# Gelu, tanh and gate products kept in PSUM, and the layers of a four-block kernel in a new order

## What was changed

- The second feed-forward's gelu is written back into its ring bank. High part, square, low part and sum are all read from there, and a bank is reused once all of them have read it. The gate's tanh likewise stays in its front bank.
- The sum of g starts with a copy by ScalarE. The square of chunk 0 goes straight into its sum, and in blocks 1 and 3 the last square is added by TensorE in the totals. There are five square buffers for three.
- The order is now: first layers of blocks 0 and 1, second of block 0, first of 2 and 3, then the second layers of blocks 1, 2 and 3 as one stream of 24 chunks.
- The x0 transposes and gates of block 1 lie in the opening. 16 matmuls whose result is unused stand there in place of 43, and the 15 of the last block are gone.
- The negated means and the variances with epsilon are computed by GpSimd in place of VectorE, and so are several small scales. GpSimd's and VectorE's shares of the split of W1 are cut otherwise. ScalarE (Sign, then Relu) computes which ternary weights lie below the threshold, in place of GpSimd and VectorE.
- The centred result and the final product stay in PSUM in blocks 1 to 3. Block 2's results and totals use other banks than before, and W_proj is loaded in two halves.

```diff
...
-SQ = 3
-WARM_START, WARM_X0, WARM_PARTS, WARM_RET, WARM_SUMS, WARM_XHAT, WARM_LAST, WARM_X2 = 11, 9, 5, 7, 2, 2, 12, 3
+SQ = 5
+WARM_START, WARM_X0, WARM_PARTS, WARM_RET, WARM_SUMS, WARM_XHAT = 1, 1, 1, 2, 1, 2
...
+            def add_square(b, c):
+                pool.wait_ge(squared, nth(b, FC, c + 1))
+                if c > 1:
+                    pool.wait_ge(sq_added, sq_count(b, c - 1))
+                total = g_sum[b % 2][:, 1]
+                pool.tensor_tensor(total, total, square[:, square_home(b, c)], ALU.add).then_inc(sq_added, 1)
...
+            def first_layers():
+                hidden_normalised(1)
+                next_x(2)
+                first_bias(1)
+                inverse_root("z", 0)
+                pick_rows()
+                x2_out(0)
+                residual(1)
+                hidden_normalised(2)
+                next_x(3)
+                for c in range(1, FC):
+                    add_square(0, c)
+                x1_out(1)
+                first_bias(2)
+                residual(2)
+                x2_out(1)
+                first_bias(3)
+                hidden_normalised(3)
+                gate_roots(0)
+                add_row(0)
+                add_row(1)
+                x1_out(2)
+                residual(3)
+                x2_out(2)
+                add_row(2)
+            def second_layers():
+                z_normalised(LAST)
+                add_square(1, 1)
+                z_multiplied(LAST)
+                for c in range(2, squares_added(1) + 1):
+                    add_square(1, c)
+                z_to_x1(LAST)
+                gate_roots(1)
+                x2_out(LAST)
+                for c in range(1, FC):
+                    add_square(2, c)
+                for c in range(1, squares_added(LAST) + 1):
+                    add_square(LAST, c)
+                    if c == 1:
+                        gate_roots(2)
+                add_row(LAST)
+                gate_roots(LAST)
...
-                    act.activation(tanh[:, m], front[m][:], ACT.Tanh, bias=bret_half[:, m:m + 1],
+                    act.activation(front[m][:], front[m][:], ACT.Tanh, bias=bret_half[:, m:m + 1],
...
             def gelu_second(b, c):
+                g = ring[c % NG]
                 act.wait_ge(up2, nth(b, FC, c + 1))
-                if b == LAST:
-                    act.wait_ge(g_added, nth(b - 1, FC - 1, max(c, 1)))
-                    act.wait_ge(g2_lo, nth(b - 1, FC, c + 1))
-                act.activation(g2[:, c], ring[c % NG][:], ACT.Gelu, scale=1.0 / NORM_SCALE).then_inc(gelu2, 1)
+                act.activation(g[:], g[:], ACT.Gelu, scale=1.0 / NORM_SCALE).then_inc(gelu2, 1)
             def squares(b, c):
-                if c >= SQ:
-                    act.wait_ge(sq_added, nth(b, FC - 1, max(c - SQ, 1)))
-                elif b == LAST:
-                    act.wait_ge(sq_added, nth(b - 1, FC - 1, FC - 1))
-                act.activation(square[:, c % SQ], g2[:, c], ACT.Square).then_inc(squared, 1)
-            def product_out(b):
-                act.wait_ge(y_stored[b % 2], 2 * 16 * (b // 2))
-                act.wait_ge(down2, nth(b, 1, 1))
-                for j in range(2):
-                    act.activation(y[:, b % 2, 2 * j:2 * j + 2].rearrange("p t d -> p (t d)"),
-                                   acc[j][:].rearrange("p t d -> p (t d)"), ACT.Copy).then_inc(moved, 1)
+                if c == 0:
+                    dst = g_sum[b % 2][:, 1]
+                    if b >= 2:
+                        act.wait_ge(sq_totals, nth(b - 2, 1, 1))
+                else:
+                    dst = square[:, square_home(b, c)]
+                    if nth(b, FC - 1, c) > SQ:
+                        last, c_last = divmod(nth(b, FC - 1, c - 1) - SQ, FC - 1)
+                        if c_last + 1 <= squares_added(last):
+                            act.wait_ge(sq_added, sq_count(last, c_last + 1))
+                        else:
+                            act.wait_ge(sq_totals, nth(last, 1, 1))
+                act.activation(dst, ring[c % NG][:], ACT.Square).then_inc(squared, 1)
...
+            def start_sum(b):
+                if b >= 2:
+                    act.wait_ge(g_totals, nth(b - 2, 1, 1))
+                act.activation(g_sum[b % 2][:, 0], ring[0][:], ACT.Copy).then_inc(g_started, 1)
...
+            def second(b, c):
+                gelu_second(b, c)
+                if b == 0 and c == 0:
+                    act.wait_ge(scales_done, 5)
+                act.wait_ge(gelu2, nth(b, FC, c + 1))
+                act.activation(g2T_hi[:, c], ring[c % NG][:], ACT.Copy, scale=gate_col[:, c:c + 1])\
+                    .then_inc(g2_hi, 1)
+                if b + 1 == LAST and c == X2T_SECOND_AT[b]:
+                    high_parts(LAST, x2T[LAST % 2][0], x2_transposed, x2_hi, transposed_to(True))
+                squares(b, c)
+                if c == 0:
+                    start_sum(b)
+            def second_layers():
+                for b in TAIL:
+                    for c in range(FC):
+                        second(b, c)
+                        if b == 1 and c == X2T_SECOND_AT[b]:
+                            high_parts(b + 1, x2T[(b + 1) % 2][0], x2_transposed, x2_hi)
...
-                last.then_inc(mv_done[n], 1)
-                dve.wait_ge(mv_done[n], nth(b, 1, 1))
-                dve.tensor_scalar(neg_mean[n][:], mv[n][:, :, 0], -1.0, None, ALU.mult)
-                dve.tensor_scalar(var_eps[n][:], mv[n][:, :, 1], var_scale, eps, ALU.mult, ALU.add)\
-                    .then_inc(st_ready[n], 1)
+                last.then_inc(st_ready[n], 1)
...
+                for t in range(TILES):
+                    product = acc_of(b)[t // 2][:, t % 2]
+                    last = dve.scalar_tensor_tensor(y[:, 0, t] if b == 0 else product, cs_row[:],
+                                                    neg_mean_g[:, t:t + 1], product, ALU.mult, ALU.add)
+                last.then_inc(centred, 1)
...
             def add_gates(b, c):
-                add_chunk(dve, b, 0, c, g2, FC, gelu2, g_added)
+                if c == 1:
+                    dve.wait_ge(g_started, nth(b, 1, 1))
+                else:
+                    dve.wait_ge(g_added, nth(b, FC - 1, c - 1))
+                dve.wait_ge(squared, nth(b, FC, c + 1))
+                total = g_sum[b % 2][:, 0]
+                dve.tensor_tensor(total, ring[c % NG][:], total, ALU.add).then_inc(g_added, 1)
             def low_gates(b, c):
-                dve.wait_ge(g2_hi, nth(b, FC, c + 1))
-                dve.scalar_tensor_tensor(g2T_lo[:, c], g2[:, c], gate_col[:, c:c + 1],
+                if c == 0:
+                    dve.wait_ge(g_started, nth(b, 1, 1))
+                else:
+                    dve.wait_ge(squared, nth(b, FC, c + 1))
+                dve.scalar_tensor_tensor(g2T_lo[:, c], ring[c % NG][:], gate_col[:, c:c + 1],
                                          g2T_hi[:, c], ALU.mult, ALU.subtract).then_inc(g2_lo, 1)
...
+            def gates_read(b, c):
+                if c == 0:
+                    pe.wait_ge(g_started, nth(b, 1, 1))
+                else:
+                    pe.wait_ge(g_added, nth(b, FC - 1, c))
+                pe.wait_ge(squared, nth(b, FC, c + 1))
+                pe.wait_ge(g2_lo, nth(b, FC, c + 1))
...
             def up_second(b, c):
                 if c >= NG:
-                    pe.wait_ge(gelu2, nth(b, FC, c - NG + 1))
-                elif b == LAST:
-                    pe.wait_ge(gelu2, nth(b - 1, FC, FC + c - NG + 1))
+                    gates_read(b, c - NG)
+                elif b > 1:
+                    gates_read(b - 1, c + NG)
                 if b == 0 and c == 0:
                     pe.wait_ge(ternary_done, 4)
                 products(ring[c % NG][:], [
...
+            def second_layers():
+                chunks = [(b, c) for b in TAIL for c in range(FC)]
+                for n in range(EARLY, len(chunks) + LAG2):
+                    if n >= LAG2:
+                        done, c_done = chunks[n - LAG2]
+                    if n < len(chunks) and chunks[n][1] > 0:
+                        up_second(*chunks[n])
+                    if n >= LAG2 and c_done == 0 and done > 1:
+                        pe.wait_ge(g_means, nth(done - 1, 2, 2))
+                        totals(done - 1, 1)
+                    if n >= LAG2:
+                        if c_done == 0:
+                            if done == 1:
+                                pe.wait_ge(z_ready, nth(LAST, 2, 2))
+                        if c_done == FC - 1:
+                            if done == LAST:
+                                pe.wait_ge(y_ready, nth(LAST - 1, TILES, 2))
+                                totals(LAST, 1)
+                            totals(done, 0)
+                        down_second(done, c_done)
+                    if n < len(chunks):
+                        b, c = chunks[n]
+                        if c == 0:
```

(130 more changed lines are left out.)

655 lines of the change are left out of this document (299 added, 356 removed).

## What the kernel has to compute

```python
def ln(x, s=1, b=0): return (x - mean(x)) * rsqrt(var(x) + 1e-5) * s + b
x0 = ln_plain(x)                                   # (16, 1024, 256)
sig = sigmoid(x0 @ W_ret + b_ret)
ret[t] = 0.5 * sig[t] + 0.5 * ret[t - 1]           # over the sequence
h = ln(x0 + ret, ln1_scale, ln1_bias)
z = h + gelu_tanh(h @ W1 + b1) @ W2 + b2           # 256 -> 1024 -> 256
x1 = x + ln(z, ln2_scale, ln2_bias)
x2 = ln_plain(x1)
g = gelu_exact(x2 @ ternary(W_fc).T)               # 256 -> 1024
out = x1 + ln(g, ln_w, ln_b) @ ternary(W_proj).T   # 1024 -> 256
# ternary(W) = sign(W) where |W| > 0.5 * mean|W|, else 0
```

## Baseline

| what | value |
|---|---|
| time, median of 3 runs | 261.29 us (260.85 to 265.53) |
| the profiled execution, its slowest core's span | 259.6 us (cores 255.1 to 259.6) |
| mean granted TensorE clock, median of die 0 / die 1 | 0.932 / 0.866 |
| TensorE busy | 229.5 us (88%) |
| VectorE busy | 215.3 us (83%) |
| ScalarE busy | 140.8 us (54%) |
| GpSimd busy | 158.4 us (61%) |
| chain that ended last | TensorE 43%, VectorE 38% of the span |

### Its profile

The page is one execution under the profiler, slowest core; times in us unless marked ns, Lnnn a source line. Parts: engine busy times, 40 slices in busy tenths (PEclk is TensorE's granted clock), DMA queues, the critical chain, the costliest instruction groups (busy, mean ns, idle before and its releaser), DMA issues.

```text
span 259.6 us, 3594 instructions; the slowest of 8 cores (255.1 to 259.6 us)
## 1 busy us (share of the span) xinstructions
PE 229.5 (88%) x1310; PEld 145.9 (56%) x1310; DVE 215.3 (83%) x438; ACT 140.8 (54%) x218; POOL 158.4 (61%) x137
## 2 busy tenths in 40 slices
PE   7698999999899999989999999889999967598190
PEld 2255646566465777655656766555776434475180
DVE  5379898999989873999786699997648999989954
ACT  2279676440384454983842748856474928189000
POOL 4205999509680893583999964748670766339602
PEclk9798678888888888888888888889999979799855
DMA  5997020000200000000000011000002000000012
GB/s 131 293 296 220 16 81 0 4 0 0 83 1 0 1 3 0 0 0 3 0 0 3 0 42 43 0 0 0 3 1 81 3 0 0 0 4 0 18 62 81
DMA packets 7537, 9.54 MB, mean 37 GB/s; under 512 B 480, under 2 KB 6880, under 8 KB 7520
## 3 DMA queue, kind: packets, MB, share of 16 engines
q1 hardware_dynamic: 7376, 9.31, 11.8%
q10 hardware_dynamic: 144, 0.02, 0.0%
HBM read 7.22 MB, written 2.10 MB: 36 GB/s over the span
## 4 chain that ended last, share of the span: by engine, by line
PE 43%; DVE 38%; issue 7%; ACT 5%; DMA 2%; POOL 2%; SPq 0%; DVEq 0%; POOLq 0%; ACTq 0%
PE acc L1032 16%; PE ring L1032 15%; DVE g_sum L248 9%; DVE g2T_lo L847 4%; DVE y L839 4%; PE front L1106 3%; PE front L1014 3%; DVE ret L782 2%; DMA wret_raw<-L_attn_W_ret_dram 2%; PE front L1032 2%; DVE x L879 2%; PE acc L1009 2%; ACT ring L492 1%; ACT g1T_hi L496 1%; DVE g1T_lo L929 1%
## 5 line engine op out<-in xcount | busy, mean ns | idle before, releaser
L1032 PE MATMUL acc<-qproj,g2T_hi 128*128 128x256 f16 x128 | 36.0, 311 | 16.0 <-DVE g2T_lo L847 15.9
L492 ACT ACTIVATE ring<-ring,b_full,w_scale 128x512 f32<-128x512 f32 x32 | 24.0, 750 | 41.1 <-PE ring L1032 40.9
L248 POOL TENSOR_TENSOR g_sum<-g_sum,square 128x512 f32<-128x512 f32 x24 | 36.9, 1536 | 9.1 <-ACT square L479 7.4
L1032 PE MATMUL acc<-w_lo,g1T_hi 128*128 128x256 f16 x128 | 38.0, 297 | 0.0
L1032 PE MATMUL acc<-w_hi,g1T_lo 128*128 128x256 f16 x128 | 38.0, 297 | 0.0
L1032 PE MATMUL acc<-w_hi,g1T_hi 128*128 128x256 f16 x128 | 38.0, 297 | 0.0
L1032 PE MATMUL acc<-qproj,g2T_lo 128*128 128x256 f16 x128 | 35.9, 311 | 0.0
L847 DVE SCALAR_TENSOR_TENSOR g2T_lo<-g,gate_col,g2T_hi 128x512 f16<-128x512 f32 x32 | 33.8, 1057 | 0.3 <-ACT g2T_hi L519 0.3
L929 DVE SCALAR_TENSOR_TENSOR g1T_lo<-ring,part_inv,g1T_hi 128x512 f16<-128x512 f32 x32 | 23.7, 745 | 11.4 <-ACT g1T_hi L496 11.4
L1032 PEld LDWEIGHTS acc<-qproj,g2T_hi 128*128 128x128 f16 x128 | 14.0, 110 | 26.6 <-DVE g2T_lo L847 22.4
L471 ACT ACTIVATE g<-ring 128x512 f32<-128x512 f32 x32 | 19.2, 599 | 16.2 <-PE ring L1032 16.2
(11 more groups left out here) (178 smaller groups left out, 496.1 us busy)
## 6 DMA issues: line engine op xcount, KB each, us to landing
x_in<-x_dram SPq DMA_DIRECT2D x3, 512.0 KB, 3.7
out_dram<-y SPq DMA_DIRECT2D x6, 256.0 KB, 2.2
w_raw<-L_attn_W_dram SPq DMA_DIRECT2D x1, 1024.0 KB, 9.1
x<-L_attn_W_dram SPq DMA_DIRECT2D x1, 1024.0 KB, 16.2
wfc_raw<-L_ffn_W_fc_dram SPq DMA_DIRECT2D x1, 1024.0 KB, 18.6
wproj_raw<-L_ffn_W_proj_dram SPq DMA_DIRECT2D x1, 1024.0 KB, 18.1
rows<-rows_dram SPq DMA_DIRECT2D x1, 640.0 KB, 16.2
x_in<-x_dram SPq DMA_DIRECT2D x2, 256.0 KB, 2.9
```

The costliest lines, as they stand in the source:

```text
L248: engine.tensor_tensor(g_sum[:, n], src[:, 0] if c == 1 else g_sum[:, n], src[:, c % slots], ALU.add)\
L492: act.activation(g[:], g[:], ACT.Gelu_apprx_tanh, bias=b1_full[:, c:c + 1], scale=w1_scale[:, 0:1]).then_inc(gelu1, 1)
L1032: mm = pe.matmul(dst, lhsT, rhs, start=first and n == 0, stop=last and n == len(parts) - 1, **kw)
```

## A guess before measuring

The prediction took TensorE to bound the kernel through its middle, with waits for VectorE's low parts in second layers. Its sum was 261.3 - 13 - 2.8 - 3 + 2 = 244.5 us; it predicted 244 us, range 235 to 255 us.

## Measured

Faster: a run takes 17.6% less time than it did.

The kernel after takes 215.85 us (median of 4 runs, 215.52 to 236.41) where the one before, run beside it, took 262.33 us (260.85 to 265.53): the ratio is 0.8239, with a 95% interval of 0.817 to 0.8309. That is 46.5 us less, and 28 us less than forecast. One of the four runs, the 236.41 us, had two cores at a clock of 0.84; it is used further down and stands outside the ratio.

What follows compares the result with a forecast made beforehand.

Steps and rivals of the forecast that it cites:

- TensorE bounds the kernel through its middle: Middle of the kernel: a window showed TensorE busy for all of its 10 us at a granted clock of 0.81.
- 13 of 15.9 us of TensorE's waiting would go: Second layers: TensorE waited 15.9 us in 12 waits for VectorE's low parts of the gates; 13 us would go.
- VectorE saves some 19 us on low parts and sums: Second layers: 32 low parts each 0.31 us shorter and 24 sums each 0.38 us shorter, some 19 us less on VectorE.
- banks held until four reads are done would cost little: Gelu banks: holding them costs little, as ScalarE's and VectorE's shares of a chunk are each below TensorE's.
- block 1's gates in the opening save 2.8 us: Block 1's gates, 12 matmuls, leave the stretch bound by TensorE for the opening, saving 2.8 us.
- the opening grows by 2 us: Opening: more on its chain and far fewer unused matmuls, so 2 us are added.
- the last totals save 3 us: Last block: totals come ahead of its last products, worth about 3 of the 3.22 us they stood at the end.
- The way to the other side: Fewer unused matmuls lower TensorE's clock, losing 10 us in the opening and 15 later: near 269 us; slower by over 2%: 0.06.

## Review

### Why the prediction was wrong

The main cause of the measured outcome: VectorE, held up by GpSimd, set the pace of the second layers. Its two operations on the second layer's gelu, the low part and the sum, took 1057 and 1129 ns on average with the gelu in SBUF beside GpSimd's additions, and 744 and 680 ns with it in PSUM. With the gelu alone put back into SBUF, everything else as after, the kernel took 247.66 us in place of 215.85, so this part is worth 31.8 of the 46.5 us in the kernel after. With GpSimd's additions of squares then cut to 8 of 512 columns, 20 of these 31.8 us came back.

The rest of the change is needed for it to be worth so much. With the gelu moved to PSUM in the old order, cores at a clock above 0.92 took 243.4 us at the median, where such cores took 255 us before and 212.3 us after; with the gelu alone put back into the kernel after, all cores together took 244.6 us. By these spans, of some 43 us, PSUM is worth 11 in the old order and 32 in the new one, and the rest of the change 10 with the gelu in SBUF and 31 with it in PSUM. How those 31 divide among the order, GpSimd's shares and the outputs kept in PSUM was not tried.

Point by point:

- That TensorE bounds the kernel through its middle, so that VectorE's relief is worth only what TensorE waited. **This step failed, and it made the forecast of the gain too small.** It rested on a window of one core at a granted clock of 0.81, in first layers. There TensorE was busy throughout at 1.00 as well, but not in the middle as a whole: in the same execution another core, at a clock of 0.99 from 60 to 200 us, had TensorE busy for only 121.6 of these 140 us, in one window of a second layer for 6.3 of 10 us with VectorE at 10, and ended 1.4 us earlier. With the kernel before and few unused matmuls, two cores of one execution at clocks of 0.81 and 0.93 took 264.0 and 255.1 us.
- That 13 of 15.9 us of TensorE's waiting would go, the largest term of the sum. The waits all but went (0.5 us were left), but the term was mis-sized: putting the gelu back alone cost 31.8 us. A low clock fills waits with slower matmuls; on the core at full clock the same waits were 22.5 us. The rates that should have been compared are those of one chunk: VectorE 1057 + 1129 ns = 2.19 us before and 1.42 us after, TensorE 1.73 us at a clock of 1.00. The order of the two is reversed.
- That VectorE saves some 19 us on low parts and sums. This held in size: 64.7 us became 42.9, with four copies moved to ScalarE. Why a PSUM operand helps was not said, and the averages hide it: the median duration was 680 and 744 ns in either memory, and the operations held up by GpSimd, up to 2830 ns long, were the difference. VectorE's whole busy time fell by 50 us, though, from 215.3 to 165.7. Of the other 28 us the final outputs are 5.7 (12.6 us became 6.9), and the forecast had no term for them.
- That banks held until four reads are done would cost little. This held in the new order, where TensorE waited for none of them in the profile after. In the old order it waited 12.7 us for such banks.
- That block 1's gates in the opening save 2.8 us and that the opening grows by 2 us. The first gelu of the first layers starts at 33.4 us after and at 33.9 us before, so the opening did not grow, although the gates are now in it. The gates' own 2.8 us were not tried.
- That the last totals save 3 us. After the last second-layer product the kernel before ran 9.3 us to the end of the span, the one after 6.8 us. This held about, at 2.5 us.
- The way to the other side, a clock lower for want of unused matmuls. It did not come: the cores' mean clocks were 0.82 to 0.95 before and 0.97 to 0.98 after. With the old number of unused matmuls put back the kernel took 214.5 us, and before with fewer of them 265.54 us beside 262.15, so their number decided nothing. In the kernel with the gelu in SBUF the clock went to 0.50 right behind 8 us in which TensorE was busy for half the time.

The kernel after is bound by TensorE over most of its second half. In the one run with two cores at a clock of 0.84, these took 234.6 us and the other six 211 to 213.6 us. A low clock now costs 22 us, where it cost 7 before (cores below 0.85 at a median of 262 us, those above 0.92 at 255 us). So the gain itself hangs on the clock: some 43 us between cores at a high clock, and 27 us between cores at 0.81 to 0.84.

### What to carry to other kernels

Compare two cores of one execution that had different clocks before you call TensorE the bound: if the span hardly follows the clock, it is not. Look at minimum, median and maximum of an operation, not at its mean: an operation whose median is 680 ns and whose longest is 2830 waits for something, and a cut of its columns gives back less than their share (8 columns still took 1224 ns at the median, and the sums' time fell by a third). Where GpSimd and VectorE work on float32 in SBUF side by side, give VectorE one operand in PSUM, and then see that no serial chain stands before the banks that are held longer: in the old order TensorE waited 12.7 us for them.

### What the runs showed of the hardware

- A shorter VectorE operation was held up no less by GpSimd. Additions of 8 columns took 152 ns at the least and 783 ns on average beside GpSimd additions of 1533 ns, and those of 512 columns 675 ns and 1129 ns. With one operand in PSUM, 28 additions of 512 columns lay within 678 to 692 ns.
- GpSimd was held up as well: its additions of 512 columns took 1532 ns at the median before, 1534 ns with the gelu alone put back into SBUF, and 1263 to 1279 ns after.
- ScalarE did not share this: its high part took 721 to 723 ns from SBUF, beside the same GpSimd work, and 687 ns on average from PSUM.
- The low clock came in pairs of cores. In one execution of the kernel before, cores 4 and 5 stood at 0.81, between TensorE's two levels, from 60 to 160 us, and the other six at 0.97 to 1.00. In every run whose cores are on record, those with a mean clock below 0.87 were one or more of the pairs 0 and 1, 2 and 3, 4 and 5, 6 and 7. The kernel after, with TensorE at 1.00 from the start to 200 us in the profile, had such a pair in one run of four. What puts a pair there was not found; the kernel after with the gelu in SBUF, and the one with the old number of unused matmuls, had none in four runs each.
